# Fewer and larger weighing products, a root by a power on GpSimd, and a new order of the layers

## The diff under test

The probabilities of both heads of a pair now lie in `PT` with zeros between them, so that one matmul with 128 x 64 weights and 64 columns serves both heads of a pair in one window. A step has 32 of them in place of 64, and successive ones write to alternate halves of the array. The copy into `PT` becomes two copies of 64 partitions. The second norm's root is `(var + eps) ** -0.5` on GpSimd, in place of Ln and Exp on ScalarE and three refining operations on VectorE. The floor of the first norm becomes a reduction by maximum over a pair whose second value is the floor. The four lists get a new order, and the bank pairs are dealt out anew.

```diff
-        PT = late.take(8, BLK)
+        PT = late.take(8, 2, BLK)
...
+        sum_buf = late.ring(2, 2, HEADS, 2)
...
-        ROWS, TURNED, VALUES, SCORES, P_TURNED, WEIGHED = (0, 2), (1, 0), 1, 1, 2, 2
-        OUT, X_TURNED, UP, CENTRED, GATES, DOWN = 0, 1, 0, 0, 1, 1
+        ROWS, TURNED, VALUES, SCORES, P_TURNED, WEIGHED = (0, 2), (1, 1), 1, 1, 2, 2
+        OUT, X_TURNED, UP, CENTRED, GATES, DOWN = 0, 1, 1, 1, 0, 1
...
-                for c in range(4):
-                    for w in range(WPB):
-                        for z in range(2):
-                            for par in range(2):
-                                hp, at = 2 * c + z, c * BLK + w * WIN
-                                m = mm(e, bank(WEIGHED, par)[halves(z), at:at + WIN], V2[halves(par), w, hp, :], PT[halves(par), hp, w * WIN:(w + 1) * WIN])
+                for pair_at in range(0, 8, 2):
+                    for w, hp in itertools.product(range(WPB), (pair_at, pair_at + 1)):
+                        o = bank(WEIGHED, hp // 4)[halves(hp % 2)].rearrange("p (c u n) -> p c u n", c=2, u=2)[:, hp // 2 % 2]
+                        m = mm(e, o[:, :, w * WIN:(w + 1) * WIN], V2[:, w, hp, :], PT[:, hp, :, w * WIN:(w + 1) * WIN])
...
-                e.activation(PT.rearrange("p h n -> p (h n)"), both(P_TURNED).rearrange("p a n -> p (a n)"), ACT.Copy).then_inc(sg("a_pt"), 1)
+                for par in range(2):
+                    m = e.activation(PT[halves(par), :, par, :], both(P_TURNED)[halves(par)].rearrange("p a (h n) -> p (a h) n", n=BLK), ACT.Copy)
+                m.then_inc(sg("a_pt"), 1)
...
-        def guess_x(e, k, *banks):
-
-            if run(k):
-                after(e, "v_var", k)
-                e.activation(x_root, x_var, ACT.Ln, bias=eps_all).then_inc(sg("a_guess"), 1)
-                after(e, "a_guess", k, 2, 1)
-                e.activation(x_root, x_root, ACT.Exp, scale=-0.5).then_inc(sg("a_guess"), 1)
...
-        def refine_x(e, k, *banks):
-            if run(k):
-                after(e, "a_guess", k, 2, 2)
-                newton(e, x_var, x_root, "v_newton", k, 3, 1)
...
+        def root_x(e, k, *banks):
+            if run(k):
+                after(e, "v_var", k)
+                after(e, "a_tok", k - 1)
+                e.tensor_scalar(x_root, x_var, 1.0, LN_EPS, ALU.mult, ALU.add).then_inc(sg("g_rx"), 1)
+                after(e, "g_rx", k, 2, 1)
+                e.tensor_tensor(x_root, x_root, minus_half, ALU.pow).then_inc(sg("g_rx"), 1)
...
         def layers_pe(e):
             for n in range(NSTEP + 4):
-                turn_qk(e, n - 1, 1, [("v_sin0", n - 1)])
+                weigh(e, n - 3)
+                project_values(e, n - 2, [("v_mask", n - 2)])
                 down(e, n - 4)
                 project_out(e, n - 3)
-                project_rows(e, n, 1)
+                project_rows(e, n, 1, [(None, n - 3), (None, n - 3), ("v_sin1", n - 1)])
+                turn_qk(e, n - 1, 1, [("a_v", n - 2)])
                 centre_x(e, n - 3)
-                project_values(e, n - 1, [("v_mask", n - 2)])
-                project_rows(e, n, 0, [("a_turned1", n - 1)])
-                turn_qk(e, n - 1, 0, [("a_v", n - 1)])
+                project_rows(e, n, 0)
+                turn_qk(e, n - 1, 0, [("a_turned1", n - 1)])
+                turn_p(e, n - 2, [("v_sin1", n), (None, n - 3)])
                 turn_x(e, n - 3)
-                turn_p(e, n - 2, [("v_sin1", n), (None, n - 3)])
+                scores(e, n - 1)
                 gates_pe(e, n - 3)
                 up(e, n - 3)
-                scores(e, n - 1)
-                weigh(e, n - 2)
...
         def layers_pool(e):
             for n in range(NSTEP + 2):
-                normalise(e, n - 1, 1)
-                add_rope(e, n - 1, 0)
-                subtract(e, n - 2)
-                normalise(e, n - 1, 0)
-                normalise_p(e, n - 2)
-                next_tables(e, n - 1)
                 add_rope(e, n, 1)
+                add_rope(e, n, 0)
+                subtract(e, n - 1)
+                normalise(e, n, 1)
+                normalise(e, n, 0)
+                normalise_p(e, n - 1)
+                root_x(e, n - 2)
+                next_tables(e, n)
```

More of the change, by code:

```diff
@@ L1 @@
+import itertools
 from contextlib import ExitStack
@@ L1253, in norm_x @@
                 freed(e, NSTEP, banks)
-                after(e, "v_newton", k, 3, 3)
+                after(e, "g_rx", k, 2, 2)
                 after(e, "p_tx", k - 1)
@@ L1314, in sum_squares @@
                 after(e, f"a_sq{i}", k)
-                after(e, "v_stat", k - 2, 4, 4)
-                e.tensor_reduce(of(stat_buf, k)[:, i, :], SQ[i], AX, ALU.add).then_inc(sg(f"v_sum{i}"), 1)
+                if k == 0:
+                    e.wait_ge(sg("zeroed"), 1)
+                after(e, "v_stat", k - 2, 4, 1)
+                e.tensor_reduce(of(sum_buf, k)[:, i, :, 0], SQ[i], AX, ALU.add).then_inc(sg(f"v_sum{i}"), 1)
         def floor_stat(e, k, *banks):
@@ L1322, in floor_stat @@
                 after(e, "v_sum1", k)
-                e.scalar_tensor_tensor(out=stat, in0=stat, scalar=NORM_FLOOR ** 2, in1=stat, op0=ALU.max, op1=ALU.max).then_inc(sg("v_stat"), 1)
+                after(e, "v_stat", k - 2, 4, 4)
+                e.tensor_reduce(stat, of(sum_buf, k).rearrange("p a h z -> p (a h) z"), AX, ALU.max).then_inc(sg("v_stat"), 1)
         def refine_stat(e, k, *banks):
@@ L1369, in sum_x @@
                 after(e, "a_sqx", k)
-                after(e, "a_guess", k - 1, 2, 1)
+                after(e, "g_rx", k - 1, 2, 1)
                 e.tensor_reduce(x_var, LSQ, AX, ALU.add).then_inc(sg("v_var"), 1)
-        def refine_x(e, k, *banks):
-            if run(k):
-                after(e, "a_guess", k, 2, 2)
-                newton(e, x_var, x_root, "v_newton", k, 3, 1)
         def gate(e, k, *banks):
@@ L1456, in start_pool @@
             e.memset(KT[:, :, 0:WIN], 0.0)
-            e.memset(V2_buf[0][:, 0], 0.0).then_inc(sg("zeroed"), 1)
+            for sums in sum_buf:
+                e.memset(sums[:, :, :, 1], NORM_FLOOR ** 2)
+            e.memset(V2_buf[0][:, 0], 0.0)
+            e.memset(PT, 0.0).then_inc(sg("zeroed"), 1)
         def delta_pe(e):
@@ L1606, in layers_pe @@
-                weigh(e, n - 2)
         def layers_act(e):
             for n in range(NSTEP + 4):
+                square_rows(e, n - 1, 0)
+                norm_x(e, n - 4)
+                copy_q(e, n - 2)
                 scale_x(e, n - 4)
-                copy_q(e, n - 2)
                 copy_p(e, n - 3)
-                guess_stat(e, n - 1)
                 gelus(e, n - 4)
                 copy_out(e, n - 3)
+                guess_stat(e, n - 1)
+                exp_scores(e, n - 2)
+                copy_v(e, n - 2)
@@ L1616, in layers_act @@
+                square_rows(e, n, 1)
                 copy_k(e, n - 1)
-                exp_scores(e, n - 2)
                 square_x(e, n - 3)
[L1619 to L1623, removed]
         def layers_dve(e):
             for n in range(NSTEP + 4):
-                cosine(e, n - 1, 0, [("a_sq0", n - 1)])
+                sum_squares(e, n - 1, 0)
+                gate(e, n - 4)
@@ L1628, in layers_dve @@
+                floor_stat(e, n - 1)
                 refine_stat(e, n - 1)
[L1629 to L1632, removed]
                 finish(e, n - 4)
+                sum_exp(e, n - 2)
+                inverse_sum(e, n - 2)
                 add_attention(e, n - 3)
-                sum_exp(e, n - 2)
+                cosine(e, n, 1, [("a_sq1", n)])
                 sum_x(e, n - 3)
-                inverse_sum(e, n - 2)
@@ L1638, in layers_dve @@
-                cosine(e, n, 1, [("a_sq1", n)])
-                refine_x(e, n - 3)
                 sine(e, n, 1)
                 sum_squares(e, n, 1)
-                sum_squares(e, n, 0)
-                floor_stat(e, n)
+                sine(e, n, 0, [("a_sq0", n)])
+                cosine(e, n, 0)
+                add_mask(e, n - 1)
+                maximum(e, n - 1)
         def layers_pool(e):
             for n in range(NSTEP + 2):
-                normalise(e, n - 1, 1)
-                add_rope(e, n - 1, 0)
@@ L1707, in arrays @@
         a[n] = np.asarray(inputs["L0_ffn_" + n])
-    a["Wo2"] = np.asarray(inputs["L0_ffn_Wo"]).reshape(DEPTH, HEADS // 4, 2, 2, DH, DIM).transpose(0, 3, 1, 2, 4, 5).reshape(DEPTH, INNER, DIM)
+    a["Wo2"] = np.asarray(inputs["L0_ffn_Wo"]).reshape(DEPTH, HEADS // 4, 2, 2, DH, DIM).transpose(0, 1, 3, 2, 4, 5).reshape(DEPTH, INNER, DIM)
     return names, {k: np.ascontiguousarray(v) for k, v in a.items()}
```

## The program it belongs to

```python
for i in range(6):                                   # DIM 128, 16 heads of 64, window 32
    # attention on x (512 tokens x 128), with the upper half of the features shifted by one token
    q, k, v = split(shift(x) @ Wqkv[i])
    q, k = rope(l2norm(q) * q_scale), rope(l2norm(k) * k_scale)     # l2norm: t / max(|t|, 1e-12)
    sim = einsum('bhwie,bhwje->bhwij', q, k_of_own_and_last_window) * 8    # 32 x 64 for each window
    out = einsum('bhwij,bhwje->bhwie', softmax(sim + mask), v_of_own_and_last_window)   # the weighing
    x = out @ Wo[i] + x
    # feed-forward, on shift(x) too
    xn = (x - mu) / sqrt(var + 1e-5) * g + b                        # the "second norm"
    a, gate = split(xn @ W1 + b1)
    x = a * gelu(gate) @ W2 + b2 + x
```

## The kernel as it stood

| | before |
|---|---|
| median of 3 runs | 859.67 us (842.88 to 903.36) |
| profiled execution | 845.49 us |
| its span, slowest core | 843.7 us |
| spans of the eight cores | 826.7 to 843.7 us |
| PE, DVE, ACT, POOL busy | 88%, 64%, 57%, 56% |
| matmuls, us busy | 12566, 743.1 |
| 360 to 600 us (in the layers) | PE 211.40, DVE 181.93, ACT 158.46, POOL 165.76 of 240.00; granted clock 0.94 |
| chain that ended last | PE 77%, DVE 8%, issue 7%, ACT 4%, POOL 3% |

### Its profile

How to read it: one execution, slowest core, us unless ns; L and a number is a source line. 1 busy time by engine, 2 the same in 40 slices (tenths; PEclk the granted TensorE clock), 3 DMA queues, 4 the chain that set the end, 5 groups by cost and what they waited for, 6 DMA issues and landing times.

```text
span 843.7 us, 29796 instructions; the slowest of 8 cores (826.7 to 843.7 us)
## 1 busy us (share of the span) xinstructions
PE 743.1 (88%) x12566; PEld 590.5 (70%) x12566; DVE 536.0 (64%) x1087; ACT 481.1 (57%) x890; POOL 469.6 (56%) x449
## 2 busy tenths in 40 slices
PE   4789999999999998579898898989998998999866
PEld 3468888888888886245676676766677776777655
DVE  2474466666655423457786878687767788777742
ACT  2654455555554322335675776667666677676645
POOL 1374367655556312168765767686667668675620
PEclk9865799999999999779998999999989999999987
DMA  8500000000000000032433243232424243311220
GB/s 201 159 2 2 2 3 3 3 3 3 3 3 2 2 3 1 0 99 76 104 79 114 77 105 108 72 101 53 124 52 102 65 137 81 98 47 51 52 58 9
DMA packets 42814, 47.61 MB, mean 56 GB/s; under 512 B 16954, under 2 KB 28344, under 8 KB 41912
## 3 DMA queue, kind: packets, MB, share of 16 engines
q1 hardware_dynamic: 41480, 44.12, 19.7%
q10 hardware_dynamic: 1200, 1.57, 0.6%
HBM read 21.03 MB, written 0.26 MB: 25 GB/s over the span
## 4 chain that ended last, share of the span: by engine, by line
PE 77%; DVE 8%; issue 7%; ACT 4%; POOL 3%; DMA 1%; DVEq 0%; SPq 0%; ACTq 0%; POOLq 0%
PE banks L169 64%; PE banks L179 13%; DVE arena L1298 2%; DVE arena L1309 1%; ACT arena L1192 1%; DVE arena L1316 1%; DMA arena<-in_xT 1%; DVE arena L744 1%; DVE arena L261 1%; POOL arena L1441 1%; DVE arena L263 1%; DVE arena L1348 1%; POOL arena L1434 1%; POOL arena L849 0%; POOL arena L1452 0%
## 5 line engine op out<-in xcount | busy, mean ns | idle before, releaser
L169 PE MATMUL banks<-arena 64*64 64x32 f32 (+6 forms) x11718 | 631.7, 252 | 63.3 <-issue 35.5
L169 PEld LDWEIGHTS banks<-arena 64*64 64x64 f32 (+3 forms) x11718 | 489.3, 140 | 187.7 <-issue 144.7
L179 PE MATMUL banks<-arena 128*128 128x128 f32 x848 | 136.1, 301 | 35.0 <-POOL arena L1441 10.1
L179 PEld LDWEIGHTS banks<-arena 128*128 128x128 f32 x848 | 104.7, 152 | 62.9 <-DVE arena L1309 18.5
L1434 POOL TENSOR_TENSOR arena<-arena 128x1024 f32<-128x1024 f32 x48 | 113.5, 2365 | 47.2 <-DVE arena L1309 47.2
L1441 POOL TENSOR_TENSOR arena<-arena 128x1024 f32<-128x1024 f32 x48 | 91.3, 1902 | 44.2 <-DVE arena L265 44.1
L849 POOL TENSOR_TENSOR arena<-arena 128x128 f32<-128x128 f32 x96 | 51.1, 534 | 88.0 <-DVE arena L744 82.1
L744 DVE SCALAR_TENSOR_TENSOR arena<-banks,arena 128x128 f32<-128x128 f32 x192 | 66.5, 350 | 43.5 <-ACT arena L651 34.4
L1447 POOL TENSOR_TENSOR arena<-arena 128x1024 f32<-128x1024 f32 x24 | 45.6, 1902 | 69.4 <-DVE arena L1353 69.4
L1298 DVE TENSOR_TENSOR arena<-banks,arena 128x1024 f32<-128x1024 f32 x48 | 58.5, 1219 | 21.9 <-ACT arena L1192 21.6
L1309 DVE TENSOR_TENSOR arena<-banks,arena 128x512 f32<-128x512 f32 x96 | 61.7, 685 | 0.0
(11 more groups left out here) (107 smaller groups left out, 737.3 us busy)
## 6 DMA issues: line engine op xcount, KB each, us to landing
arena<-arena SPq DMA_DIRECT2D x144, 128.0 KB
arena<-in_Wqkv SPq DMA_DIRECT2D x6, 1536.0 KB, 6.9
arena<-arena SPq DMA_DIRECT2D x84, 64.0 KB
arena<-in_Wo SPq DMA_DIRECT2D x6, 512.0 KB
arena<-in_W SPq DMA_DIRECT2D x6, 341.0 KB
arena<-in_Wv ACTq DMA_DIRECT2D x1, 768.0 KB, 10.2
arena<-in_Wg SPq DMA_DIRECT2D x1, 768.0 KB, 6.5
arena<-in_Wo SPq DMA_DIRECT2D x1, 768.0 KB, 7.3
```

Of the source, the lines that this page charges most:

```text
L169: return e.matmul(o, lhsT, rhs, start=start, stop=stop, skip_group_check=True)
L179: return e.transpose(o, i, mat["ident"][0:n, 0:n])
```

## Forecast, written ahead of the run

The prediction took TensorE to bound the layers. From 843 us, 33 us less for the weighing over 24 steps and 3 us of new waits gave 813 us, between 788 and 845 us.

## On the chip

Run time went down by 4.1%.

The changed kernel took 818.45 us (median of 5 runs, 806.63 to 866.33) where before took 859.67 us (median of 5, 842.88 to 903.36). The ratio is 0.9586, with a 95% interval of 0.9489 to 0.9682. In some executions of any of these kernels the cores of one die run at a lower granted clock than the others, and the ratios leave those out. The profiled execution took 810.43 us; its spans are 795.9 to 808.6 us.

The account below looks back on a forecast made before the run.

Parts of the forecast that it names:

- TensorE bounds the layers, and its long pause lies inside the weighing: In the layers' chain TensorE works nearly without a break; its one long pause, 1.87 us of issue, lies inside the weighing.
- The weighing falls from 3.93 us a step to 2.4 to 2.6, 1.4 us or 33 us in all: TensorE's weighing, with records halved to 64 and columns doubled, saves about 1.4 us in each of 24 steps: 33 us.
- the pauses were to go altogether: In the weighing, 1.5 us of pause a step should go: small score and weighing records separated, 192 instead of 256.
- faster work in the array, 2.43 us busy down to 1.75: Weighing records: 64 of 64 columns take 1.75 us if alternate halves run side by side; the old took 2.43 us busy.
- The new order and the root bring no gain and cost 3 us of new waits: Root on GpSimd behind normalising the probabilities: the turn of x hangs on it, risking some tenths; 3 us of new waits.
- The old root is off the path, so its removal is worth nothing: Root leaving ScalarE and VectorE is off the path; the normalising copy's 0.6 us wait was covered by TensorE's other work.
- The strongest way to the other side: Halves don't overlap (gain 0.4 us a step), root's chain or hand-over pauses 1 us: 857 us; slower by over 2%: 0.11.

## Review

### Why the prediction was right, and where it wasn't

The forecast was 813 us and a faster kernel; 818.45 us and a ratio of 0.9586 were measured. The main cause of the outcome is the new weighing, and it works through the supply of TensorE's instructions. Read at one granted clock of 0.94, the cores of the kernel before have 825 us, with the new weighing alone 808, with the new order and the new root alone 818, and with both 802. The ratios agree on the ranking: 0.9555 (0.9469 to 0.9640) for the weighing alone, 0.9895 (0.9842 to 0.9947) for the order and the root alone; the first is flattered, as the kernel before had a lower clock on that chip (0.90 against 0.93). That the number came out close is in part luck: two terms were off and one was left out, and their errors cancelled.

- **TensorE bounds the layers, and its long pause lies inside the weighing.** Right, though it was not the only one: the same 40 us of the chain hold one of 0.58 us in the weighing before and one of 1.68 us in the weighing after. The prediction left open what the pause is. The traces show it: TensorE waits for the next packet of its own program, 256 instructions of 16 KB, and goes on 1.2 to 1.7 us after it lands. Before had 27 such pauses and 40.0 us a core in the layers, after 11 and 18.5 us.
- **The weighing falls from 3.93 us a step to 2.4 to 2.6, 1.4 us or 33 us in all.** The mechanism was right, the term too large: the mean went from 3.89 to 2.71 us, 1.18 us a step or 28 us, with the pauses inside counted both times. Two parts of it differ from the argument. The two halves of the array overlap by 1.7 (64 records of 64 columns take 2.02 us, where one after the other they would take 3.46), not by 2 as in the 1.75 us of the prediction. The Trainium skill ("TensorEngine Tiling (Array Packing)", Theoretical Speedup) gives up to 2 where the small dimension of a tile is at most 64; this trace shows 1.7. And the pauses were to go altogether; about 0.7 us a step stayed, in fewer and on average longer ones.
- **Part of the gain was to be faster work in the array, 2.43 us busy down to 1.75.** This part missed. With its instructions at hand the old weighing took 2.00 us at the least, in the new order of the lists, and the new one 2.02; in the kernel before the old weighing took 2.03 us in the mean once its pauses are taken out. The 2.43 us of busy time includes the tail of the last record before a pause (a record counts as 225 ns) and stretches at half clock. So the 64 larger records save instructions, not array time. That their halves alternate is needed to keep it even: with four products in a row to one half the shortest weighing took 2.64 us, and the kernel had 11 us more at equal clock.
- **The clock was not in the sum.** Pauses were followed by stretches at 1.2 GHz in place of 2.4: 37.5 us of them a core before, 16.7 after, worth about 10 us, an estimate by half of the difference. At one clock of 0.94 the two kernels are 23 us apart, where the slowest cores of the profiled executions are 35 us apart; the rest is mostly clock. That this made up for the weighing term's shortfall is luck.
- **The new order and the root bring no gain and cost 3 us of new waits.** Too low: the order spares pauses for instructions even with the old weighing (17 with 29.9 us instead of 27 with 40.0), and eight of the transposes wait less (their piece takes 0.87 us instead of 1.44). A new wait came too: the 17 transposes ahead of the scores take 2.55 instead of 2.27 us. In sum the order and the root gave 7 to 8.5 us at equal clock by themselves, and 5 to 6 us on top of the new weighing. That the pauses are fewer because the weighing no longer follows the scores directly fits the traces, but no run moved that piece alone.
- **The old root is off the path, so its removal is worth nothing.** This step failed. It held for the old order, where TensorE waited for the copy behind the root 0.5 us in 19 steps. In the new order the turn of x follows the centring sooner, and with the old root put back the kernel took 883.72 us, ratio 1.0257, or 858.86 us, ratio 1.0203, with the refinement moved ahead of two large pieces of VectorE; read at one clock of 0.94 that is 856 and 843 us, against 802 of the changed kernel. The 17 transposes then took 5.57 and 4.66 us. So in this order the root's chain does set the time: from the sum to the copy it took 2.72 us in a step with the old root and 1.54 us with the power on GpSimd. Whether another place for the old root would do, and what the new root is worth in the old order, no run shows.
- **The strongest way to the other side (no overlap of the halves, and a new pause of 1 us a step from the root's chain: 857 us)** did not come: the halves overlap by 1.7, and the power on GpSimd brought no such pause. A pause of that kind, of 1.5 to 2.4 us a step, came with the old root in the new order.

### What to carry to other kernels

Count TensorE's instructions where many small matmuls follow each other, not only their columns: here 256 instructions came every 3.2 to 3.7 us at best, and 128 small matmuls with their loads, which are 256 instructions, ran through in 1.4 us. Pauses that start in the middle of such a run, at a fixed distance in the program, and end a little after an instruction packet lands are of this kind; fewer, larger products, or large products put between the small ones, take some of them away (27 a core became 11, and 15 with the larger products alone), and the clock's falls with them as long as no wait for data takes their place: with the larger products alone a core had one fall to 1.2 GHz or none, with the old root put back 13 to 18. When a new order of the work shortens the way between two hand-overs, a chain of tiny operations that was free in the old order may set the time in the new: judge it in the order in which it will run.

### What was not expected of the hardware

- Pauses for instructions took 40 us a core of 843.7 in the kernel before. After the change four of the eleven on the slowest core took 2.6 to 4.0 us, the others 0.5 to 1.7. All four long ones fell where other transfers were under way, but two short ones, of 0.73 and 1.67 us, fell where the DMA engines were busier (a share of 0.96 and 0.86, against 0.21 to 0.67 around the long ones). So what lengthens them stays open.
- Matmuls with small weights overlap, each by less than the number that fit side by side: the scores' 128 records of 64 columns, with 64 x 32 weights, take 1.41 us, 4.9 times less than one after the other at 0.845 ns a column (433 ns for the 512 columns of the largest), and the new weighing, with 128 x 64 weights, 1.7 times less. Eight weights of the first size and two of the second fill the 128 x 128 of the largest weights here.
- With the old root put back, late or early in VectorE's list, the pauses for instructions shrink (to 5.8 and 8.8 us a core, from 18.5) although the kernels are slower: TensorE's waits for data and those for instructions cover each other and must not be added.
